# A fused graph network block: adjacency loads on another queue, products placed ahead of two barriers, and two pieces of TensorE work reordered

## The chip, the cores and the metric

The kernel runs on one of the eight cores of one Trainium2 chip. The time is the device time of one execution in microseconds (us). Five engines work side by side and meet through semaphores: TensorE (PE; its weight loads are listed as PEld), VectorE (DVE), ScalarE (ACT), GpSimd (POOL) and SyncE (SP), which here issues most of the DMAs. Rows with a small q (SPq, POOLq) are the sequencers of these engines.

## The reference

One block on 1250 nodes with 1024 features and 20000 edges, in float32. Cut to what is computed:

```python
xn = layernorm(x)
# graph: two layers of mean aggregation, W of 1024 x 1024
h   = relu(xn @ W_self0 + mean_of_neighbours(xn) @ W_neigh0 + b0)
gnn =      h  @ W_self1 + mean_of_neighbours(h)  @ W_neigh1 + b1
# linear attention: 16 heads of 64, 256 features a head
q, k, v = split(xn @ w_qkv)
fm = lambda z: exp(z @ proj - max(z @ proj))
kv, k_sum = sum_t(fm(k) * v), sum_t(fm(k))
mix = (fm(q) @ kv / (fm(q) @ k_sum + 1e-6)) @ w_out + b_out
x = x + gnn + mix
# 1024 -> 512 -> 1024 with quantized weights and activations
x = x + bit_linear(silu(conv1d(bit_linear(layernorm(x), w1))), w2)
```

## The kernel before

**Stages.** The program is a row of five stages: nodes, sage0 (first graph layer), attention, sage1 (second graph layer) and tail (output projection of the attention, the sum, and the feed-forward part). Each stage is a block in which every engine has its own instruction stream. At its end each engine has a drain instruction and then meets the others at a barrier; the next stage starts for all engines together. The three barriers that matter here are recorded under the lines of their stages: L739 between sage0 and attention, L1106 between attention and sage1, L1719 between sage1 and tail.

**Products.** A float32 product is made of three passes: operands are split into a high part and the rest, and hi x hi, hi x lo and lo x hi are summed in a PSUM bank (L144 to L146 in exact_product; L1567 to L1569 for the key and query projections of attention; L1646 to L1648 for the fill products). The 1024 inputs are eight chunks of 128 (KC), so one output tile takes 24 matmuls. Nodes are ten row tiles of 125 (NT, M), or three column tiles of 418, 418 and 414 (CT). Weight panels of sage1 are 256 columns wide (PW). The splits are made by GpSimd (L1246 for wk_hi, L1264 for v_hi), ScalarE (L2236 in the tail) and VectorE (L1446 for wk_lo, L2380 in the tail).

**Sage0.** Its last TensorE work is a sum over the adjacency (L1077, L1079). The key weights of attention's first head pair, next_hi and next_lo, have already been split there. They lie in the buffer that the trace names graph_wide.

**Attention.** It goes over eight head pairs (HP). TensorE first computes the three key tiles of pair 0: gemm("k", 0, 0, 24) on the split weights of sage0. Then, for each pair, come projections on the feature matrix (L1581), the feature exponentials on ScalarE (L1335) after a maximum on VectorE (L1457), the sum of keys and values (which needs raw_v, split at L1264), the queries, and in multiply(hp, s), s = 0 to 4, the product of two row tiles of queries with the sum. For each s GpSimd splits the result into att_hi (L1256) and att_lo (L1258), and SyncE stores both parts to DRAM (L1200, L1201). att_hi and att_lo have one buffer each: the cast of step n + 1 waits until the stores of step n have landed. SyncE's order is written out by hand: load_w, load_p, load_v of the coming pair, then stores. For the first pair, raw_v is loaded after the barrier, behind the query weights and proj.

**Last queries.** In the last head pair TensorE has no further keys to project. In their place it computes fill(t) for t = 0 to 5 (FILL): the product of row tile t of the first layer's output with the first neighbour panel of sage1 (late_wn_hi, late_wn_lo, split at L1526), into the two ps_g banks. EARLY = 3 of these stand among the queries of steps 2, 3 and 4, one half before multiply(hp, s - 2) and one half behind it; the others come after the last multiply.

**Adjacency.** Sage1 reads the adjacency from DRAM in five pairs of row tiles, 1000 B a row and partition (late_adj). The first ADJ_EARLY = 2 pairs are loaded at the end of attention, by GpSimd, after the last split. spread_dma (L120, L121) cuts such a load into 112 and 13 partitions.

**Sage1 and tail.** Sage1 loops over four panels on TensorE and leaves behind the first half of the split output weights (freed_out_first), and the attention's result for row tiles 0 and 1 (freed_o_even, later_o_odd). The tail's TensorE then makes product(t, i), row tile t by column half i of 512, in the order (0,0), (1,0), (0,1), (1,1), (2,0) and so on, in two PSUM banks in turn. VectorE's add (L2389) empties a bank into x. The second half of the weights is split at the start of the tail: its last quarter, raw3, is loaded by GpSimd as its first instruction (L2078), then split by ScalarE and VectorE into late_out_second.

**PSUM.** Each stage before allocates its own banks: ps_p in sage0 and sage1, ps_g in attention, ps_x in the tail.

## Time and profile before

| | |
|---|---|
| median of 3 runs | 1477.09 us (1476.67 to 1480.19) |
| the profiled execution | 1474.94 us |
| its span in the trace | 1473.1 us |
| TensorE busy | 1409.8 us, 96% of the span |
| VectorE, ScalarE, GpSimd busy | 753.0, 605.8, 311.5 us |
| mean granted TensorE clock | 0.989 of full speed |

All times of rows come from that one execution and count from the start of its span. A window's row gives for each engine the busy time in the stretch and the number of instructions; a timeline's row gives the start, the length, the engine, the line, the operation with its tiles, and in brackets how long the engine stood idle before and what released it. A granted clock of 1.00 is the upper of the clock's two levels, 2.4 GHz, and about 0.5 the lower, 1.2 GHz.

### The profile page before, as it was taken

The numbers are of one execution on the slowest core, as the hardware profiler recorded it, in microseconds if no ns is written. First come the engines' busy times: TensorE is split into PE (matmuls) and PEld (weight loads), VectorE is DVE, ScalarE is ACT, GpSimd is POOL, SyncE is SP. The second block draws the span as 40 slices with busy tenths as digits, with TensorE's granted clock in tenths as the row PEclk, the third lists the DMA queues.
The fourth block names the chain that finished last, engine by engine and source line by source line (L and its number), as shares of the span: only waits on it lengthen the run. The fifth ranks groups of instructions, "written<-read, shape, count | busy, mean of one in ns | idle before, by whom it ended". The sixth has DMA issues, their size and how long they took to land. (4 is left out here: it accounts for less than half of the span.)

```text
span 1473.1 us, 25239 instructions
## 1 busy us (share of the span) xinstructions
PE 1409.8 (96%) x9776; PEld 1338.7 (91%) x9778; DVE 753.0 (51%) x1523; ACT 605.8 (41%) x1334; POOL 311.5 (21%) x349
## 2 busy tenths in 40 slices
PE   6999999999999899999999999859999999999996
PEld 5899999999999899999999999859999999977774
DVE  7687562131413366766766766612231223267787
ACT  3388421121322466766766766511111212214444
POOL 2011000000000337448358356220000000000012
PEclk9999999999999999999999999979999999999999
DMA  9241632232413502212212203666031222473313
GB/s 241 46 100 34 214 108 77 78 107 73 141 56 103 147 8 82 64 33 82 61 36 82 61 18 125 216 174 175 22 97 32 85 70 60 131 224 99 84 57 112
DMA packets 138930, 140.39 MB, mean 95 GB/s; under 512 B 41177, under 2 KB 126083, under 8 KB 138446
## 3 DMA queue, kind: packets, MB, share of 16 engines
q1 hardware_dynamic: 133707, 119.93, 27.7%
q0 software_dynamic: 5120, 19.06, 4.5%
q8 instruction: 68, 1.11, 0.3%
q14 instruction: 35, 0.29, 0.1%
HBM read 94.77 MB, written 44.19 MB: 94 GB/s over the span
## 5 line engine op out<-in xcount | busy, mean ns | idle before, releaser
L1335 ACT ACTIVATE att_feat<-att_ps_z,att_neg_max 125x256 f32<-125x256 f32 x320 | 132.9, 479 | 98.5 <-DVE att_neg_max L1457 52.3
L1457 DVE TENSOR_REDUCE att_neg_max<-att_ps_z 125x2 f32<-125x512 f32 x160 | 103.3, 683 | 55.1 <-PE att_ps_z L1582 54.1
L1278 POOL TENSOR_TENSOR att_k_lo<-att_feat,att_k_hi 125x512 fp32r<-125x512 f32 x80 | 108.4, 1373 | 5.2 <-ACT att_k_hi L1344 2.0
L1933 PE MATMUL sage_ps_a<-late_p,late_adj 125*125 125x256 f32 x400 | 96.5, 281 | 0.0
L1935 PE MATMUL sage_ps_a<-late_p,late_adj 125*125 125x256 f32 x400 | 96.4, 281 | 0.0
L1847 ACT ACTIVATE sage_mean<-sage_ps_a,all_inv_col 125x256 f32<-125x256 f32 x40 | 19.0, 476 | 183.0 <-PE sage_ps_a L1935 183.0
L144 PE MATMUL sage_ps_p<-late_wn_hi,turned_hi 128*125 128x256 f32 x272 | 77.4, 285 | 15.5 <-DVEq L1907 15.5
L144 PE MATMUL sage_ps_s<-late_ws_hi,turned_hi 128*125 128x256 f32 x320 | 90.0, 281 | 1.8 <-DVE sage_mid L1894 1.4
L144 PE MATMUL sage_ps_p<-graph_wide_hi,turned_hi 128*125 128x256 f32 x320 | 89.8, 281 | 0.7 <-PEq L157 0.7
L145 PE MATMUL sage_ps_p<-graph_wide_lo,turned_hi 128*125 128x256 f32 x320 | 89.8, 281 | 0.0
L145 PE MATMUL sage_ps_s<-late_ws_lo,turned_hi 128*125 128x256 f32 x320 | 89.8, 281 | 0.0
L146 PE MATMUL sage_ps_s<-late_ws_hi,turned_lo 128*125 128x256 f32 x320 | 89.7, 280 | 0.0
L146 PE MATMUL sage_ps_p<-graph_wide_hi,turned_lo 128*125 128x256 f32 x320 | 89.7, 280 | 0.0
L1079 PE MATMUL sage_ps_n<-graph_adj,sage_p_lo 125*128 125x418 f32 (+1 forms) x240 | 84.5, 352 | 0.0
L1077 PE MATMUL sage_ps_n<-graph_adj,sage_p_hi 125*128 125x418 f32 (+1 forms) x240 | 84.5, 352 | 0.0
L1264 POOL CAST att_v_hi<-att_raw_v 125x1280 fp32r<-125x1280 f32 x8 | 10.1, 1262 | 344.7 <-DMA att_raw_v<-v 338.9
L1889 DVE TENSOR_TENSOR sage_mean<-sage_mean,sage_x_in 125x256 f32<-125x256 f32 x40 | 17.1, 426 | 128.3 <-ACT sage_mean L1847 128.2
L145 PE MATMUL sage_ps_p<-late_wn_lo,turned_hi 128*125 128x256 f32 x272 | 76.9, 283 | 0.0
L146 PE MATMUL sage_ps_p<-late_wn_hi,turned_lo 128*125 128x256 f32 x272 | 76.9, 283 | 0.0
L1933 PEld LDWEIGHTS sage_ps_a<-late_p,late_adj 125*125 125x125 f32 x400 | 74.3, 186 | 0.0
L1935 PEld LDWEIGHTS sage_ps_a<-late_p,late_adj 125*125 125x125 f32 x400 | 74.3, 186 | 0.0
L1479 DVE TENSOR_TENSOR att_qf_lo<-att_ps_t,att_qf_hi 128x500 fp32r<-128x500 f32 x80 | 51.2, 674 | 37.9 <-ACT att_qf_hi L1369 37.9
(334 smaller groups left out, 4500.8 us busy)
## 6 DMA issues: line engine op xcount, KB each, us to landing
sage_raw_f<-in_L_ffn_w SPq DMA_DIRECT2D x16, 512.0 KB, 4.1
adj_dram<-graph_adj SPq DMA_DIRECT2D x1, 5468.8 KB
late_adj<-adj_dram POOLq DMA_DIRECT2D x5, 1093.8 KB, 9.1
att_raw_v<-v SPq DMA_DIRECT2D x8, 625.0 KB
oT_hi<-att_att_hi SPq DMA_DIRECT2D x40, 125.0 KB, 1.7
oT_lo<-att_att_lo SPq DMA_DIRECT2D x40, 125.0 KB, 1.9
sage_x_in<-in_x SPq DMA_DIRECT2D x40, 125.0 KB
mid<-sage_mid SPq DMA_DIRECT2D x40, 125.0 KB
```

The costliest lines, as they stand in the source:

```text
L144: pe.matmul(out, lh, rh, start=first, stop=False)
L145: pe.matmul(out, lh, rl, start=False, stop=False)
L146: last = pe.matmul(out, ll, rh, start=False, stop=final)
L1077: pe.matmul(ps_n[t][:, 0:WIDTH[t]], p_hi[0:M, a, at], adj[0:M, a, cols(t)], start=(a == 0), stop=False)
L1079: last = pe.matmul(ps_n[t][:, 0:WIDTH[t]], p_lo[0:M, a, at], adj[0:M, a, cols(t)], start=False, stop=(a == NT - 1))
L1278: nc.gpsimd.tensor_tensor(k_lo[0:M, t % 2, :], feat[0:M, t % 2, :], k_hi[0:M, t % 2, :].bitcast(F32), ALU.subtract).then_inc(k_ready, 1)
L1335: last = nc.scalar.activation(feat[0:M, t % 2, h * NF:(h + 1) * NF], ps_z[t % 2][0:M, h * NF:(h + 1) * NF], ACT.Exp, bias=neg_max[0:M, t % ...
L1457: nc.vector.tensor_reduce(neg_max[0:M, t % 2, :], ps_z[t % 2][0:M, :].rearrange("p (h f) -> p h f", h=2), AX_X, ALU.max, negate=True).then ...
L1479: nc.vector.tensor_tensor(qf_lo[:, n % 2, :, half(t)], ps_t[t % 2][:, 0:4 * M].rearrange("p (c n) -> p c n", n=M), qf_hi[:, n % 2, :, half ...
L1847: nc.scalar.activation(mean[0:M, t % 2, :], ps_a[t % 2][0:M, 0:PW], ACT.Copy, scale=inv_col[0:M, t:t + 1]).then_inc(mean_ready, 1)
L1933: pe.matmul(ps_a[t % 2][0:M, 0:PW], adj[0:M, t // 2, a, of(t)], p_hi[a], start=(a == 0), stop=False)
L1935: last = pe.matmul(ps_a[t % 2][0:M, 0:PW], adj[0:M, t // 2, a, of(t)], p_lo[a], start=False, stop=(a == NT - 1))
```

## The change

**Two kept banks.** Two PSUM banks are now allocated once, in program(), and sage0's ps_p, attention's ps_g, sage1's ps_p and the tail's ps_x are all these two (the trace will name them kept). What one stage leaves in them the next one can read.

**Sage0 to attention.** Sage0's TensorE ends with the first of the three key tiles of pair 0, 24 matmuls into the second kept bank; it waits for next_ready, a new semaphore at the end of the split of next_lo. Attention starts its keys at the second tile.

**Sage1 to tail.** Sage1's TensorE ends with product(0, 0) of the tail, 24 matmuls into the first kept bank. It waits for the split weights and the loads of o, which sage1 itself made already. The tail starts at product(1, 0).

**Adjacency.** The loads of the first two pairs are issued by SyncE, behind the stores of steps 0 and 1 of the last head pair and ahead of those of steps 2, 3 and 4; they wait until all projections are done (z_done). GpSimd has no such load any more.

**Last queries.** The first half of fill 0 stands behind multiply(7, 0) in place of before it. Fill 3 is split: a half before multiply(7, 3), which was straight behind the last turned queries, and a half between multiply(7, 3) and multiply(7, 4).

```diff
@@ stage_sage0 @@
-        ps_p = [m.bank(f"ps_p{i}") for i in range(2)]
+        ps_p = kept_banks
...
+            pe.wait_ge(next_ready, 1)
+            for k in range(KC):
+                out = ps_p[1][:, 0:WIDTH[0]]
+                pe.matmul(out, next_hi[:, k, :], xT_hi[:, k, cols(0)], start=(k == 0), stop=False)
+                pe.matmul(out, next_hi[:, k, :], xT_lo[:, k, cols(0)], start=False, stop=False)
+                pe.matmul(out, next_lo[:, k, :], xT_hi[:, k, cols(0)], start=False, stop=(k == KC - 1))
@@ stage_attention, SyncE @@
+            sp.wait_ge(z_done, HP * 2 * NT)
+            for i in range(ADJ_EARLY):
+                spread_dma(sp, adj[:, i, :, :].bitcast(F32), adj_dram[:, :, 2 * i * M:2 * (i + 1) * M], adj_in[i])
             for s in (2, 3, 4):
                 store(HP - 1, s)
@@ stage_attention, GpSimd @@
-            pool.wait_ge(z_done, HP * 2 * NT)
-            pool.wait_ge(g_done["q"], HP * CT)
-            for i in range(ADJ_EARLY):
-                spread_dma(pool, adj[:, i, :, :].bitcast(F32), adj_dram[:, :, 2 * i * M:2 * (i + 1) * M], adj_in[i])
@@ stage_attention, TensorE @@
-                        elif s >= STEPS - EARLY:
+                        elif s > STEPS - EARLY:
                             fill(s - (STEPS - EARLY), 0, KC // 2)
...
                     elif s >= STEPS - EARLY:
+                        if s == STEPS - EARLY:
+                            fill(0, 0, KC // 2)
                         fill(s - (STEPS - EARLY), KC // 2, KC)
...
-            gemm("k", 0, 0, CT * KC, start_up=True)
+            pe.sem_inc(g_done["k"], 1)
+            gemm("k", 0, KC, (CT - 1) * KC, start_up=True)
...
+            fill(EARLY, 0, KC // 2)
             multiply(HP - 1, 3)
+            fill(EARLY, KC // 2, KC)
             multiply(HP - 1, 4)
-            for t in range(EARLY, FILL):
+            for t in range(EARLY + 1, FILL):
                 fill(t, 0, KC)
@@ stage_sage1 @@
+            pe.wait_ge(out_ready, 2)
+            pe.wait_ge(o_in, 64)
+            exact_product(pe, ps_p[0][0:M, :].rearrange("p (a n) -> p a n", n=PW),
+                          [(o_first[0][:, 0, k, :], o_first[0][:, 1, k, :], out_parts[:, :, 0, k, :], out_parts[:, :, 1, k, :])
+                           for k in range(KC)])
@@ stage_tail @@
-            product(0, 0)
+            pe.sem_inc(x_done, 1)
             product(1, 0)
```

**Where the instructions now stand.** SyncE at the end of attention, before: the last reloads of the first layer's output (turned), and then the stores of the last head pair, of which the first pair of rows is shown and four more like it follow.

```order
L1234 DMA turned_lo<-hT_lo 128x8x418
L1234 DMA turned_hi<-hT_hi 128x8x414
L1234 DMA turned_lo<-hT_lo 128x8x414
L1200 DMA oT_hi<-att_att_hi 128x250
L1201 DMA oT_lo<-att_att_lo 128x250
```

GpSimd at the same place, before: the last multiplication, cast and split of the attention's result, and behind them the adjacency loads (the first pair is shown, the second is alike).

```order
L1253 TENSOR_TENSOR att_att<-att_num,att_den 128x250
L1256 CAST att_att_hi<-att_att 128x250
L1258 TENSOR_TENSOR att_att_lo<-att_att,att_att_hi 128x250
L120 DMA late_adj<-adj_dram 112x10x250
L121 DMA late_adj<-adj_dram 13x10x250
```

SyncE, after: the stores of step 1, both adjacency pairs, the first store of step 2.

```order
L1207 DMA oT_hi<-att_att_hi 128x250
L1208 DMA oT_lo<-att_att_lo 128x250
L120 DMA late_adj<-adj_dram 112x10x250
L121 DMA late_adj<-adj_dram 13x10x250
L120 DMA late_adj<-adj_dram 112x10x250
L121 DMA late_adj<-adj_dram 13x10x250
L1207 DMA oT_hi<-att_att_hi 128x250
```

So the four loads have moved from the end of GpSimd's stream to a place in SyncE's, ahead of six stores.

TensorE around the first barrier (L739), before: the last sum over the adjacency, the barrier's branch, the first key projection.

```order
L1077 MATMUL sage_ps_n<-graph_adj,sage_p_hi 128x414
L1079 MATMUL sage_ps_n<-graph_adj,sage_p_lo 128x414
L739 UNCONDITIONAL_BRANCH
L1555 UNCONDITIONAL_BRANCH
L1567 MATMUL att_ps_g<-turned_hi,graph_wide_hi 128x418
L1568 MATMUL att_ps_g<-turned_lo,graph_wide_hi 128x418
L1569 MATMUL att_ps_g<-turned_hi,graph_wide_lo 128x418
```

TensorE there, after: the same last sum, now followed by the projection's first matmuls.

```order
L1078 MATMUL sage_ps_n<-graph_adj,sage_p_hi 128x414
L1080 MATMUL sage_ps_n<-graph_adj,sage_p_lo 128x414
L1088 MATMUL kept<-turned_hi,graph_wide_hi 128x418
L1089 MATMUL kept<-turned_lo,graph_wide_hi 128x418
L1090 MATMUL kept<-turned_hi,graph_wide_lo 128x418
```

And the end of these 24 matmuls, the barrier, and what follows it.

```order
L1089 MATMUL kept<-turned_lo,graph_wide_hi 128x418
L1090 MATMUL kept<-turned_hi,graph_wide_lo 128x418
L739 UNCONDITIONAL_BRANCH
L1561 UNCONDITIONAL_BRANCH
L1573 MATMUL kept<-turned_hi,graph_wide_hi 128x418
L1574 MATMUL kept<-turned_lo,graph_wide_hi 128x418
L1575 MATMUL kept<-turned_hi,graph_wide_lo 128x418
```

One of three key tiles has moved to the other side of the barrier; the other two follow it.

TensorE around the third barrier (L1719 before, L1731 after), before: the loop's end, the barrier's branch, product(0, 0).

```order
L1941 COMPARE_AND_BRANCH
L1719 UNCONDITIONAL_BRANCH
L2095 UNCONDITIONAL_BRANCH
L144 MATMUL tail_ps_x<-freed_out_first,freed_o_even 125x512
L145 MATMUL tail_ps_x<-freed_out_first,freed_o_even 125x512
L146 MATMUL tail_ps_x<-freed_out_first,freed_o_even 125x512
```

TensorE there, after: the loop's end is followed by product(0, 0).

```order
L1953 REGISTER_ALU
L1953 COMPARE_AND_BRANCH
L144 MATMUL kept<-freed_out_first,freed_o_even 125x512
L145 MATMUL kept<-freed_out_first,freed_o_even 125x512
L146 MATMUL kept<-freed_out_first,freed_o_even 125x512
```

The last of its 24 matmuls then stands ahead of the barrier, and product(1, 0), on later_o_odd, behind it.

```order
L146 MATMUL kept<-freed_out_first,freed_o_even 125x512
L1731 UNCONDITIONAL_BRANCH
L2112 UNCONDITIONAL_BRANCH
L144 MATMUL kept<-freed_out_first,later_o_odd 125x512
L145 MATMUL kept<-freed_out_first,later_o_odd 125x512
L146 MATMUL kept<-freed_out_first,later_o_odd 125x512
```

The whole product has changed sides; nothing else did.

## Rows read from the trace of the kernel before

**Rows 1.** The page's first part: busy time, share of the span, instructions
```profile
PE 1409.8 (96%) x9776; PEld 1338.7 (91%) x9778; DVE 753.0 (51%) x1523; ACT 605.8 (41%) x1334; POOL 311.5 (21%) x349
```

**Rows 2.** TensorE waits, 905-960 and 960-1285: who <- whom: us, times, longest
```profile
PE att_ps_g L1646 <- DVE late_wn_lo L1526: 2.2, 1, 2.2
PE att_ps_o L144 <- ACT att_den L1381: 1.7, 1, 1.7
PE sage_ps_p L144 <- DVEq L1907: 15.5, 1, 15.5
```

**Rows 3.** Sequencers at attention's end (L1106): ns min/median/max, first to last start
```profile
L1106 SPq DRAIN  x1: 7/7/7, 958.5 to 958.5; - x1
L1106 POOLq DRAIN  x1: 14412/14412/14412, 958.7 to 958.7; - x1
L1106 DVEq DRAIN  x1: 458/458/458, 958.8 to 958.8; - x1
```

**Rows 4.** Timeline, GpSimd, 905-1006: start us, length us, instruction [idle <-releaser]
```profile
952.66 0.39 POOL L1256 CAST att_att_hi<-att_att 128x250 fp32r<-128x250 f32 x1 [1.48 <-DMA oT_lo<-att_att_lo]
957.36 0.95 POOL L120 DMA_DIRECT2D late_adj<-adj_dram  x1
959.83 0.60 POOL L121 DMA_DIRECT2D late_adj<-adj_dram  x1
```

**Rows 5.** Timeline, SyncE's queue, 905-1006
```profile
946.05 0.32 SPq L1200 DMA_DIRECT2D oT_hi<-att_att_hi  x1
950.34 0.32 SPq L1200 DMA_DIRECT2D oT_hi<-att_att_hi  x1
957.81 0.43 SPq L1201 DMA_DIRECT2D oT_lo<-att_att_lo  x1
```

**Rows 6.** Windows: us, PE, PEld, DVE, ACT, POOL, PEclk, DMA share, GB/s
```profile
482.20:486.00 3.80, 3.80 (x12) 3.62 (x13) 0.00 (x0) 0.30 (x1) 0.00 (x0) 0.55 0.78 212
486.00:497.40 11.40, 11.40 (x62) 11.25 (x61) 4.19 (x6) 3.39 (x6) 2.89 (x2) 1.00 0.81 212
912.00:930.00 18.00, 13.75 (x94) 12.48 (x93) 9.80 (x16) 9.36 (x26) 5.03 (x5) 0.91 1.05 381
960.00:972.50 12.50, 0.00 (x0) 0.00 (x0) 0.00 (x0) 0.00 (x0) 0.42 (x1) 0.52 0.85 193
1004.00:1009.00 5.00, 5.00 (x45) 5.00 (x44) 1.22 (x3) 0.43 (x1) 1.11 (x2) 1.00 1.11 337
```

**Rows 7.** Sequencers at the first graph layer's end (L739)
```profile
L739 PEldq DRAIN  x1: 3588/3588/3588, 474.5 to 474.5; - x1
L739 SPq DRAIN  x1: 7/7/7, 481.2 to 481.2; - x1
```

**Rows 8.** Timelines, 482-503: TensorE, GpSimd, VectorE, in order of time
```profile
482.19 0.46 PE L1567 MATMUL att_ps_g<-turned_hi,graph_wide_hi 128*128 128x418 f32 x1 [4.18 <-PEq L1700]
494.42 1.26 POOL L1264 CAST att_v_hi<-att_raw_v 125x1280 fp32r<-125x1280 f32 x1 [338.92 <-DMA att_raw_v<-v]
498.43 1.04 POOL L1246 CAST att_wk_hi<-att_raw_k 128x1024 fp32r<-128x1024 f32 x1
499.52 1.23 DVE L1446 TENSOR_TENSOR att_wk_lo<-att_raw_k,att_wk_hi 128x1024 fp32r<-128x1024 f32 x1
502.40 0.38 PE L1581 MATMUL att_ps_z<-att_pj_hi,att_kT 128*125 128x256 f32 x1 [0.86 <-ACT att_feat L1335]
```

**Rows 9.** Timelines, 1285-1298: TensorE, then ScalarE and VectorE
```profile
1285.05 0.76 PE L144 MATMUL tail_ps_x<-freed_out_first,freed_o_even 128*125 128x512 f32 x1 [2.37 <-PEq L1719]
1292.09 0.39 PE L144 MATMUL tail_ps_x<-freed_out_first,later_o_odd 128*125 128x512 f32 x1
1297.67 0.39 PE L144 MATMUL tail_ps_x<-late_out_second,freed_o_even 128*125 128x512 f32 x1
1291.42 1.91 ACT L2236 CAST late_out_second<-tail_raw 128x2048 fp32r<-128x2048 f32 x1 [3.12 <-DMA tail_raw<-in_L_mix_w_out]
1295.84 0.69 DVE L2389 TENSOR_TENSOR tail_x<-tail_ps_x,tail_x 125x512 f32<-125x512 f32 x1
```

More of the change, by code:

```diff
@@ L791, in stage_sage0 @@
         next_hi_ready = m.sem("next_hi_ready")
+        next_ready = m.sem("next_ready")
         f_in = m.sem("f_in")
@@ L1000, in _ @@
                     dve.wait_ge(next_hi_ready, 1)
-                    nc.vector.tensor_tensor(next_lo, next_raw, next_hi.bitcast(F32), ALU.subtract)
+                    nc.vector.tensor_tensor(next_lo, next_raw, next_hi.bitcast(F32), ALU.subtract).then_inc(next_ready, 1)
                     for t in range(CT):
@@ L1099, in stage_attention @@
                     hT_hi_dram, hT_lo_dram, next_raw, w_next, wn_hi, wn_lo, p_parts, v_out, h_out, k_first, adj,
-                    adj_dram):
+                    adj_dram, kept_banks):
     with ExitStack() as stack:
@@ L1132, in stage_attention @@
         att = space.sb("att", [P, PAIR], F32)
-        ps_g = [m.psum(f"ps_g{i}", [P, BANK]) for i in range(2)]
+        ps_g = kept_banks
         ps_z = [m.psum(f"ps_z{i}", [P, BANK]) for i in range(2)]
@@ L1725, in stage_sage1 @@
         x_in = space.sb("x_in", [P, 2, PW], F32)
-        ps_p = [m.bank(f"ps_p{i}") for i in range(2)]
+        ps_p = kept_banks
         ps_a = [m.bank(f"ps_a{i}") for i in range(2)]
@@ L1985, in stage_tail @@
         spare = rest.sb("spare", [P, 2], F32)
-        ps_x = [m.bank(f"ps_x{i}") for i in range(2)]
+        ps_x = kept_banks
         ps_h = [m.bank(f"ps_h{i}") for i in range(2)]
@@ L2533, in _, with program @@
             both_halves(9)
-def program(nc, x, edges, W_self0, W_neigh0, b0, W_self1, W_neigh1, b1, w_qkv, w_out, b_out, proj,
+def program(nc, stack, x, edges, W_self0, W_neigh0, b0, W_self1, W_neigh1, b1, w_qkv, w_out, b_out, proj,
             ffn_w1T, ffn_conv_w, ffn_conv_b, ffn_w2T, out):
@@ L2564, in program @@
                 xT_hi, xT_lo, adj, x_all, wide, v_dram)
+    kept_banks = [stack.enter_context(nc.psum_tensor(f"kept{i}", [P, BANK], F32)) for i in range(2)]
     sage0, h_out, k_first = stage_sage0(
         nc, Space(nc, "sage0", graph.at), nodes, W_neigh0, W_self0, b0, ffn_w1T, ffn_w2T, xT_hi, xT_lo, adj, adj_dram,
-        wide, inv_col, ident, ones_r, unit_w, hT_hi, hT_lo, w1T_dram, w2T_dram, w_qkv[:, D:2 * D])
+        wide, inv_col, ident, ones_r, unit_w, hT_hi, hT_lo, w1T_dram, w2T_dram, w_qkv[:, D:2 * D], kept_banks)
     later = Space(nc, "later", turned.at)
@@ L2620 @@
     out = nc.dram_tensor("out", (N, D), F32, kind="ExternalOutput").ap()
-    program(nc, *args, out)
+    with ExitStack() as stack:
+        program(nc, stack, *args, out)
     run = run_bass_kernel_spmd(nc, [arrays], core_ids=[0])
```

12 lines of the change are left out of this document (6 added, 6 removed).

## The prediction

> **What bounds the kernel now.** I read the page's first part, then TensorE's waits, then what ends each of them. PE is busy nearly all the time [rows 1]; its long waits stand where one stage ends and the next begins. The list of waits from the end of attention onwards has one of 15.5 us at the first product of the second graph layer, beside waits of 2.2 and 1.7 us among the last queries [rows 2]. The sequencers' rows at that stage end say why: every engine drains and then meets the others; SyncE's drain takes 7 ns and VectorE's ends at 959.3, but GpSimd's lasts 14.4 us, to 973.1 [rows 3]. GpSimd had just issued the four loads of the first two adjacency pairs, from 957.36 to 960.4 [rows 4]; its drain ends when their data have landed. SyncE drains in 7 ns although its last store was issued at 957.81, ended only by 958.24 and needs some 2 us to land [rows 3, 5]. So a transfer in flight holds the barrier when GpSimd issued it, and not when SyncE did.
>
> **Attention to second layer: loads on SyncE.** The 14.4 us drain goes. What is late next? SyncE's order is now: stores of step 1, the four loads, stores of steps 2, 3 and 4. att_hi and att_lo have one buffer, so GpSimd makes step n+1 only when the stores of step n have landed. That chain is visible: stores issued at 950.34, GpSimd goes on at 952.66 [rows 4, 5], which is 2.3 us; from there to SyncE's last issue, at 958.24, are 5.6 us, and 0.3 more to its drain at 958.5 [rows 3].
>
> The loads hold 2.5 MB (125 partitions x 10 x 1000 B, twice). They are issued behind the step-1 stores: 946.05 + 0.8, less 1.4 for the reordering below, so 945.4 (their other condition, all 160 projections done, is true earlier). Their pace on SyncE's queue is not in the trace. Nearest rows: 337 GB/s in a stretch with 1 KB pieces on that queue, 381 GB/s in one with 1.7 KB pieces, 193 GB/s for these same pieces from GpSimd [rows 6]. I take 337, since queue and piece size are nearest: 7.4 us. I assume that the step-2 stores, on the same queue, land behind the loads: 945.4 + 7.4 + 2.3 = 955.1. Then 5.9 us to SyncE's drain and 0.15 to the release: 961.2 in place of 973.3, **a gain of 12.1**. Ends: at 381 GB/s 13; at 193 GB/s 6.6 (13 us of loading, stores landed at 960.7, release 966.7); if the stores pass the loads, VectorE is last, at about 958, a gain of 15.2. PE restarts after several idle us either way, so I count no difference in its clock there.
>
> A page speaks against this edit. The Trainium skill, DMA: Bandwidth & Descriptors, section "Issuing engines are not separate DMA queues", says that all issuing engines share the same 16 DMA engines and that issuing elsewhere saves only issue time. What it would make here is the rival "issue time only" below. The trace agrees that the data take as long from anywhere; it does not agree that issue time is all, since the 14.4 us are a drain.
>
> **Last queries: two reorderings.** The first half of fill 0 waits 2.2 us for late_wn_lo; behind it stand the products of step 0, whose inputs are ready. Swapped, those 12 matmuls (about 0.12 us each: 45 in 5.0 us [rows 6]) run in 1.4 us of that wait and 0.75 us of it remain. The second: fill 3 is split around the products of step 3, so that 1.4 us of it lie in the 1.7 us wait for att_den. On PE that would be 2 to 3 us. But PE is not the last to arrive there: after the change SyncE's stores are. Only the first counts, in that the step-1 stores come 1.4 us earlier; that is in the sum above. Price of the second: nothing, under that cover; without it a gain of at most 1.7.
>
> **First layer to attention: 24 products before the barrier.** PE's last sum ends at 478.06 and the others arrive at 481.2 [rows 7]; PE resumes at 482.19, idle for 4.18 [rows 8]. The 24 matmuls (about 0.19 us each, 62 in 11.4 us [rows 6]) take 4.6 us, to 482.65. PE now arrives last and the release moves from 481.2 to 482.65, **1.45 later for everybody**. In return PE has 24 fewer products behind it. Does that help? The first work that needs anything else is the third projection, at 502.40, where PE already waits 0.86 us for a feature [rows 8]. Back along that chain: the feature waits for VectorE's maximum, which stands behind late wk_lo at 499.52, which needs GpSimd's wk_hi (498.43 + 1.04 = 499.47), which follows the split of raw_v, which starts when raw_v lands, at 494.42 [rows 8]. raw_v is loaded by SyncE after the barrier. So that chain moves by the whole 1.45, and PE only waits longer. **A loss of 1.4.** The wait grows from 0.86 to about 2.4 us (PE also stops before the third tile, for ScalarE and VectorE to empty the first), and such waits cost clock: after the 4.18 us the granted clock was 0.55, near 1.2 GHz, and 12 matmuls took the 3.8 us of 20 [rows 6]; waits of 2.2 and 1.7 us among the last queries show no such loss. Half a chance of 1.4 us makes **2.1**; ends 1.4 and 2.9. A gain is excluded as long as raw_v's chain ends last.
>
> **Second layer to tail: 24 products before the barrier.** Here PE's sums end at 1282.7 and it resumes at 1285.05, idle for 2.37. A product of 24 takes 5.58 us warm (1292.09 to 1297.67) and 7.04 us for the first one, cold (1285.05 to 1292.09) [rows 9]. Carried, it ends at 1288.26; the release moves from 1284.9 to 1288.4, 3.45 later. After it PE has one product (5.6 us) instead of two before it needs the first VectorE addition, for product (0,1). That addition comes at 1295.84 + 0.69, behind both splits of the second weight half; the last quarter is loaded by GpSimd after the barrier, split by ScalarE from 1291.42, when it has landed, and then by VectorE [rows 9]: release + 11.6. Before, PE's two products covered this (12.7 us); now they end at 1294.1, and product (0,1) starts at 1300.1, not 1297.67: **2.4 later**. PE stands for 6 us, longer than the 2.37 and 4.18 us after which it ran at half clock, so I add 1.8 (between 1.46, the cost of the cold product above, and 2.2): **4.2**. Ends: 2.4 with no clock loss, 6 if the x loads of SyncE, no longer held by the late stores, also slow the quarter by 1 to 2 us. What follows (the load of o for row tile 2, the next products, normalization) hangs on the end of product (0,1), so nothing gives it back.
>
> **Sum.** -12.1 + 2.1 + 4.2 = -5.8. The profiled execution took 1474.94 us (span 1473.1): 1469.1. The median of the three timed runs is 2.15 above it, 1477.09: 1471.3.
>
> **Rivals.**
> - *Products free at both barriers.* If raw_v and the last weight quarter came early, the change would gain 4.6 - 1.45 = 3.1 and 1292.09 - 1288.5 = 3.6 there: -18.8, 1458.3. For: PE idles in both places. Against: the chains above. 0.07.
> - *Stores pass the loads.* Gain 15.2 at the middle barrier: -8.9, 1468.2. For: a store is small. Against: one queue. 0.14.
> - *Loads at GpSimd's pace.* 193 GB/s: -6.6 + 6.3, 1476.8. For: the same pieces. Against: 337 and 381 on SyncE's queue. 0.12.
> - *Dearer restarts.* The losses at their upper ends, 2.9 and 6: -3.2, 1473.9. 0.12.
> - *Issue time only* (the page's rule; the edit then does not do what it says): the release moves by GpSimd's issue alone, 957.36 to 960.43, 3.1: +3.2, 1480.3. Against: the 7 ns drain. 0.05.
> - *Slower: the loads crawl.* raw_v, 0.64 MB over 125 partitions on SyncE's queue, has landed 13.2 us after the release [rows 7, 8], which may be as slow as 48 GB/s. At that pace the 2.5 MB need 52 us and hold the single-buffered stores: release near 1006, time 1516. It decides from about 190 GB/s down: there the middle gain falls under 6.3 and the kernel is slower than before. Against: the loads are cut into 112 and 13 partitions, and ran at 193 so cut. 0.05. The Trainium skill, same page, section "Why a DMA increments its semaphore by 16 and not by 1", has the number of engines divide the partition count, which would leave 125 partitions few of them and 112 all; no run here shows the count, but it would make this rival rarer.
>
> **How the numbers follow.** The forecast has 0.45, with an own range of 1468.5 to 1474. A measurement tells about 0.3%, 4.4 us. Of the 0.45 I put 0.09 within it; with the free products and the passing stores, faster is 0.36 + 0.07 + 0.14 = 0.57. Same is 0.09 + 0.12 + 0.12 + 0.03 of issue time only = 0.36; slower 0.02 + 0.05 = 0.07. The range leaves out the free products below and the two last rivals above: 1465.5 to 1477.
>
> **What would show it.** GpSimd's drain at the middle barrier falls from 14.4 us to under 0.1, and PE's wait there from 15.5 to about 5; GpSimd's cast for step 3 waits 5 us or so for a store. PE resumes about 1.5 us later at the first barrier and waits longer at the third projection; behind the third barrier a wait of about 6 us stands before product (0,1). I am wrong if the stores land before the loads, if PE reaches the third projection later than its feature, or if the weight quarter comes sooner after the release.

## The result and the profile after

The changed kernel takes **1481.96 us** (median of nine runs, 1479.98 to 1487.59), the kernel before 1478.93 us (nine runs beside them, 1476.45 to 1480.19). The ratio is 1.0028 [1.0015, 1.0041]: 4.1 us slower, where 5.8 us faster was forecast; the time lies above the range. The profiled execution of the changed kernel took 1484.35 us (span 1482.5), 9.4 us more than the one of before, so that pair shows a larger difference than the medians.

The page's first part, for [rows 1]: TensorE is as busy as it was, to 0.3%.

```profile
PE 1413.3 (95%) x9776; PEld 1341.2 (90%) x9778; DVE 752.2 (51%) x1523; ACT 605.9 (41%) x1334; POOL 308.5 (21%) x345
```

Reading the same event in both traces gives the account by stage. Line numbers have moved: the three barriers are now L739, L1113 and L1731, the bank's name is kept.

| event | before | after | later by | of it in this stretch |
|---|---|---|---|---|
| last sum of the first layer ends | 478.0 | 478.9 | 0.9 | +0.9 (two executions; nothing is changed up to here) |
| first sum of keys and values starts | 505.4 | 509.1 | 3.7 | +2.8 (first barrier) |
| middle barrier opens | 973.3 | 970.4 | -2.9 | -6.6 |
| last sum of the second layer ends | 1282.7 | 1280.7 | -2.0 | +0.9 |
| product (1,1) of the tail starts | 1303.3 | 1312.8 | 9.5 | **+11.5 (third barrier)** |
| end of the span | 1473.1 | 1482.5 | 9.4 | -0.1 |

TensorE's waits after, in three stretches around the barriers (who <- whom: us in total, times, longest), for [rows 2] and the idle times in [rows 8, 9]:

```profile
PE att_ps_z L1587 <- ACT att_feat L1341: 3.9, 1, 3.9
PE kept L1573 <- DVE att_kT L1458: 2.9, 1, 2.9
PE kept L1573 <- PEq L739: 1.2, 1, 1.2
...
PE kept L144 <- DVEq L1919: 9.8, 1, 9.8
PE kept L1652 <- DVE late_p L1537: 0.9, 1, 0.9
PE att_ps_o L144 <- ACT att_den L1387: 0.3, 1, 0.3
...
PE kept L144 <- DVE tail_x L2406: 12.0, 1, 12.0
```

**The middle barrier** gained about half of what was forecast: TensorE's wait fell from 15.5 to 9.8 us. The sequencers there, for [rows 3] (duration in ns, start):

```profile
L1113 DVEq DRAIN  x1: 458/458/458, 961.5 to 961.5; - x1
L1113 POOLq DRAIN  x1: 822/822/822, 968.3 to 968.3; - x1
L1113 SPq DRAIN  x1: 7/7/7, 970.2 to 970.2; - x1
```

GpSimd's long drain is gone, 0.8 us for 14.4, and SyncE is now the last to arrive. Its queue and GpSimd's timeline say why (start, length, instruction; in brackets the idle time before and its releaser), for [rows 4, 5]:

```profile
949.09 0.32 SPq L1207 DMA_DIRECT2D oT_hi<-att_att_hi  x1
949.45 0.47 SPq L1208 DMA_DIRECT2D oT_lo<-att_att_lo  x1
949.96 0.65 SPq L120 DMA_DIRECT2D late_adj<-adj_dram  x1
...
952.33 1.63 SPq L121 DMA_DIRECT2D late_adj<-adj_dram  x1
954.00 0.52 SPq L1207 DMA_DIRECT2D oT_hi<-att_att_hi  x1
954.57 0.60 SPq L1208 DMA_DIRECT2D oT_lo<-att_att_lo  x1
...
964.25 0.39 POOL L1266 CAST att_att_hi<-att_att 128x250 fp32r<-128x250 f32 x1 [9.16 <-DMA oT_lo<-att_att_lo]
```

The stores of step 2 are issued at 954.0 to 955.2, land at 964.2 behind the loads, and hold the single att_hi and att_lo: GpSimd stands for 9.16 us. From the first load's issue at 949.96 to this landing are 14.3 us, for the loads and the stores behind them; the forecast had 7.4 + 2.3. A window over them (us, then busy time of PE, PEld, DVE, ACT and POOL, granted clock, share of the DMA engines, GB/s), for [rows 6]; beside the 2.5 MB of the loads it holds 0.5 MB of stores:

```profile
950.00:964.20 14.20, 9.93 (x81) 9.37 (x79) 6.01 (x7) 4.07 (x11) 2.58 (x4) 1.00 0.93 211
```

**The third barrier** lost almost three times what was forecast (11.5 us in this pair of traces, for 4.2). Behind it the last weight quarter (tail_raw) and the rows of x (tail_x) are loaded. GpSimd and SyncE, first before, then after, where the two engines that wait for them (ScalarE and TensorE) are shown too:

```profile
1286.87 0.33 SPq L120 DMA_DIRECT2D tail_x<-mid  x1
1285.47 0.92 POOL L2078 DMA_DIRECT2D tail_raw<-in_L_mix_w_out  x1 [280.36 <-POOLq L1719]
1291.69 0.57 POOL L2080 DMA_DIRECT2D tail_w1T<-w1T  x1 [5.31 <-DMA tail_raw<-in_L_mix_w_out]
```

```profile
1286.58 0.33 SPq L120 DMA_DIRECT2D tail_x<-mid  x1
1286.97 0.92 POOL L2095 DMA_DIRECT2D tail_raw<-in_L_mix_w_out  x1 [284.76 <-POOLq L1731]
1299.59 0.57 POOL L2097 DMA_DIRECT2D tail_w1T<-w1T  x1 [11.71 <-DMA tail_raw<-in_L_mix_w_out]
1299.32 1.90 ACT L2253 CAST late_out_second<-tail_raw 128x2048 fp32r<-128x2048 f32 x1 [9.50 <-DMA tail_raw<-in_L_mix_w_out]
1304.57 0.76 PE L144 MATMUL kept<-late_out_second,freed_o_even 128*125 128x512 f32 x1 [12.03 <-DVE tail_x L2406]
```

Before, the x loads follow the quarter by 1.40 us; after, they are 0.39 us ahead of it. The quarter is split from 12.35 us after its issue on (1299.32), before from 5.95 us after (1291.42, [rows 9]): **6.4 us** that the prediction did not have. Product (0,1) then starts at 1304.57, 18.2 us behind the release (12.8 before), and takes 8.2 us in place of 5.6, at a granted clock of 0.50 in its first 4 us, the lower level, after those 12 us of waiting:

```profile
1304.57:1308.57 4.00, 4.00 (x10) 3.10 (x11) 1.97 (x3) 0.00 (x0) 0.00 (x0) 0.50 0.52 207
```

### The profile page after: what moved, and what is told of

Same layout as the page of the kernel before. It is cut to its first block and busy times, and to the rows that moved or that the text cites. A ratio compares the mean times of both kernels' runs of the same rounds, so it can differ in the third digit from the quotient of the medians.

```text
span 1482.5 us, 25241 instructions
## 1 busy us (share of the span) xinstructions
PE 1413.3 (95%) x9776; PEld 1341.2 (90%) x9778; DVE 752.2 (51%) x1523; ACT 605.9 (41%) x1334; POOL 308.5 (21%) x345
## 3 DMA queue, kind: packets, MB, share of 16 engines
q8 instruction: 68, 1.11, 0.3%
## 5 line engine op out<-in xcount | busy, mean ns | idle before, releaser
L144 PE MATMUL kept<-graph_wide_hi,turned_hi 128*125 128x256 f32 x320 | 89.8, 281 | 0.7 <-PEq L157 0.7
L145 PE MATMUL kept<-graph_wide_lo,turned_hi 128*125 128x256 f32 x320 | 89.8, 281 | 0.0
L146 PE MATMUL kept<-graph_wide_hi,turned_lo 128*125 128x256 f32 x320 | 89.7, 280 | 0.0
L144 PE MATMUL kept<-late_wn_hi,turned_hi 128*125 128x256 f32 x272 | 77.6, 285 | 9.8 <-DVEq L1919 9.8
L1274 POOL CAST att_v_hi<-att_raw_v 125x1280 fp32r<-125x1280 f32 x8 | 10.1, 1262 | 347.0 <-DMA att_raw_v<-v 340.8
L146 PE MATMUL kept<-late_wn_hi,turned_lo 128*125 128x256 f32 x272 | 77.2, 284 | 0.0
L145 PE MATMUL kept<-late_wn_lo,turned_hi 128*125 128x256 f32 x272 | 77.2, 284 | 0.0
L1491 DVE RECIPROCAL att_den<-att_den 128x250 f32<-128x250 f32 x40 | 68.4, 1709 | 4.3 <-ACT att_den L1387 4.1
```

The source lines that it names most:

```text
L144: pe.matmul(out, lh, rh, start=first, stop=False)
L145: pe.matmul(out, lh, rl, start=False, stop=False)
L146: last = pe.matmul(out, ll, rh, start=False, stop=final)
L1491: nc.vector.reciprocal(den[:, n % 2, :], den[:, n % 2, :]).then_inc(inv_ready, 1)
```

## The experiments

The change has four parts that can be had apart: the loads on SyncE, the two reorderings, the product carried over the first barrier and the one over the third. Ratios are to the kernel before, run on the same chip, with 95% intervals; a part's us are its ratio's distance from 1, times 1478. All kernels of this section but one_pair_gpsimd also have the two kept banks, which were not measured by themselves.

### Which part costs what

The product over the third barrier alone, and the change without it:

```diff
 # carry_tail_only: before, with these lines; all_but_carry_tail: after, without them
+            pe.wait_ge(out_ready, 2)
+            pe.wait_ge(o_in, 64)
+            exact_product(pe, ps_p[0] ..., o_first[0], out_parts)   # product(0, 0)
```

> The kernel before with one part of the change alone: product (0,0) of the tail computed by TensorE ahead of the third barrier. Theory (transfer): SyncE no longer ends the second layer last, so its loads of x are issued before GpSimd's load of the last weight quarter (raw3) has started to move, and that quarter lands some 12 us after its issue in place of 6; product (0,1) then waits some 12 us and TensorE restarts at half clock: 9 to 11.5 us slower than before. Rival (later barrier alone): raw3 takes 6 us as before and the loss is the later release and the restart, 4 to 5 us slower, with a wait of about 6 us.

> The changed kernel with product (0,0) of the tail back behind the third barrier; the rest of the change stays. Theory (transfer): what is left is a loss of 2.9 us at the first barrier and a gain of 6.6 us at the middle one, so 3 to 4 us faster than before. Rival (later barrier alone): the third barrier cost only 4 to 5 of what the changed kernel lost, so this one is within 1 us of before.

carry_tail_only: **1.0068 [1.0055, 1.0082], +10.1 us**. all_but_carry_tail: **0.9944 [0.9931, 0.9958], -8.3 us**, more than the 3 to 4 expected: that sum was made from one pair of traces, and the runs below give the first barrier a smaller loss and the middle one a larger gain. The first one's trace, GpSimd and TensorE:

```profile
1305.15 0.57 POOL L2087 DMA_DIRECT2D tail_w1T<-w1T  x1 [11.66 <-DMA tail_raw<-in_L_mix_w_out]
1310.12 0.76 PE L144 MATMUL kept<-late_out_second,freed_o_even 128*125 128x512 f32 x1 [12.01 <-DVE tail_x L2396]
```

The same 12.0 us as in the changed kernel, without its other three parts. So the loss sits in this part, and the other three together are a gain.

The product over the first barrier, alone, and the change without it:

```diff
 # carry_attention_only: before, with these lines; all_but_carry_attention: after, without them
+            pe.wait_ge(next_ready, 1)
+            for k in range(KC):
+                ...   # first key tile, 24 matmuls, at the end of sage0
```

> The kernel before with the first key tile carried over the first barrier alone. As the two profiles read: the release 1.5 us later, TensorE's wait before the third projection 3 us longer, half clock behind it, 2 to 3 us slower than before. Rival: within 1 us of before, as the pairs of runs with and without it have it.

> The changed kernel with the first key tile back behind the first barrier; the rest of the change stays. If the carried tile costs what the two profiles show (2.9 us: a release 1.5 later, then a wait of 3.9 us and half clock), this is about 3 us faster than the changed kernel, 1 us slower than before. Rival: the carried tile costs nothing, the two profiles differ by chance there; then it is as slow as the changed kernel, about 4 us slower than before.

carry_attention_only: 1.0012 [1.0003, 1.0022], **+1.8 us**. all_but_carry_attention: 1.0018 [1.0009, 1.0027], 1.5 us below the whole change. A third pair with and without the tile, all_but_carry_tail and loads_and_order, differs by 0.3 us, less than its noise. So it is a small loss, of the forecast size (2.1) or less.

The loads with both reorderings, the loads alone, the reorderings alone (all three without carried products):

> The kernel before with the adjacency loads on SyncE and the two reorderings, and both products back behind their barriers. Theory: the loads take 13 us on SyncE's queue as on GpSimd's, and the single-buffered stores of step 2 land behind them, so the middle barrier gains 6.6 us and no more: 6 to 7 us faster than before. Rival (the prediction's size): 12 us faster, where the changed kernel lost the rest elsewhere.

> The kernel before with the adjacency loads on SyncE alone, no reordering, no carried product. Theory: the reorderings only bring the stores of step 1 some 1.4 us earlier, so this gains 1 to 2 us less than loads_and_order: 6.5 to 8 us faster than before. Rival: the reorderings are worth nothing, the gain is that of loads_and_order, 8.6.

> The kernel before with the two reorderings alone. Theory of the prediction (TensorE is not last at the middle barrier; the split of the last step, and with it GpSimd's loads, come 1 to 1.5 us earlier): 1 to 1.5 us faster than before. Rival (the reorderings are worth the 4 us by which loads_and_order and loads_only differ, since shorter waits among the last queries keep TensorE's clock up): 3 us or more faster than before.

loads_and_order: 0.9942 [0.9929, 0.9956], **-8.6 us**. loads_only: 0.9972 [0.9962, 0.9983], -4.1. order_only: 0.9982 [0.9973, 0.9991], -2.7. In loads_and_order the loads are issued at 945.48 (the prediction had 945.4), GpSimd's cast of step 3 waits 9.52 us, and the barrier opens at 965.9: the prediction had 961.2 at 337 GB/s and 966.7 at 193. The gain of 8.6 (some 2 either way) lies above its theory's 6 to 7 and well under the rival's 12; the 4.1 of loads_only lie under both of its forecasts (6.5 to 8, and 8.6).

The reorderings brought more than the 1.4 counted: with the loads beside them 4.5 us (loads_and_order against loads_only, some 2.5 either way). order_only's 2.7 has an interval from 1.3 to 4.0 and leaves theory and rival open. Before, GpSimd's last cast of att_hi ahead of the last head pair starts at 907.58 and the next one at 938.75, 31.2 us later. Without the reorderings the same two are 32.0, 33.0 and 31.9 us apart (carry_tail_only, loads_only, carry_attention_only); with them 29.0 in order_only, loads_and_order, all_but_carry_tail and all_but_carry_attention, and 29.9 in the changed kernel. TensorE has two waits of some length in that stretch, one of 1.4 us for att_feat and the one for late_wn_lo, 2.2 us without the reorderings and about 0.5 with them. The two waits and a window in the kernel before:

```profile
918.58 0.38 PE L1581 MATMUL att_ps_z<-att_pj_hi,att_qT 128*125 128x256 f32 x1 [1.40 <-ACT att_feat L1335]
927.67 0.38 PE L1646 MATMUL att_ps_g<-late_wn_hi,turned_hi 128*125 128x256 f32 x1 [2.19 <-DVE late_wn_lo L1526]
...
918.00:922.00 4.00, 3.42 (x18) 3.22 (x19) 1.63 (x3) 2.40 (x7) 0.51 (x1) 0.69 1.06 381
```

the second wait and a window in loads_only:

```profile
930.16 0.58 PE L1646 MATMUL kept<-late_wn_hi,turned_hi 128*125 128x256 f32 x1 [2.17 <-DVE late_wn_lo L1526]
...
930.00:934.00 4.00, 3.83 (x18) 3.84 (x19) 2.57 (x5) 2.52 (x6) 0.00 (x0) 0.50 1.07 383
```

and loads_and_order, whose work is some 3 us earlier:

```profile
922.00:926.00 4.00, 3.02 (x22) 2.62 (x23) 2.99 (x7) 2.24 (x8) 0.00 (x0) 1.00 1.06 384
926.00:930.00 4.00, 3.48 (x30) 3.28 (x29) 3.23 (x5) 2.01 (x5) 0.00 (x0) 1.00 1.06 380
```

All five profiled kernels without the reorderings have a stretch at the lower clock level there, but not behind the same wait. Four of them wait 2.2 us for late_wn_lo; behind that wait the clock is at the lower level in three (loads_only, carry_tail_only, carry_attention_only) and at 1.00 in the kernel before. With the reorderings ten of twelve stay at 1.00 throughout. The other stretches at the lower level stand behind the 1.4 us wait, which all seventeen have: in before and one_pair_gpsimd, and also in the changed kernel (0.50 from 926 to 930) and early_gpsimd. The 1.7 us wait for att_den, which the second reordering cuts to 0.3, comes later (948.21 in before); no lower level follows it before TensorE stops at the barrier, and it can't lengthen the distance between the two casts. So the 2 to 4 us of that distance belong to the first reordering: some 1.7 us of waiting, and in three kernels clock. The two were not run apart.

### Why the third barrier costs 10 and not 4

If the order of the two loads is the cause, putting the quarter first must give back some 6 us while the carried product stays. Two ways: the quarter on SyncE, ahead of the x loads; or the x loads held until the quarter is there.

```diff
 # quarter_first: after, with
+            sp.dma_start(raw3[:, :, :], panel(w_out, 3, PW)).then_inc(raw_in, 16)
             for i in range(2):
                 sp.wait_ge(mid_out[i], ...)
-            pool.dma_start(raw3[:, :, :], panel(w_out, 3, PW)).then_inc(raw_in, 16)
 # x_waits: after, with
+            sp.wait_ge(raw_in, 16)
             for t in range(3):
                 load_mid(t)
```

> The changed kernel with the load of the last weight quarter (raw3) issued by SyncE as the tail's first instruction, ahead of its loads of x, in place of by GpSimd. Theory (transfer: the x loads, ahead of raw3, hold it up): raw3 lands 5 to 6 us after its issue in place of 12.4, the wait before product (0,1) falls from 12 to about 5 us, and the kernel is 6 to 8 us faster than the changed one, 2 to 4 us faster than before. Rival (raw3 is slow for another reason, such as the last stores of the second layer): it still lands after 10 us or more, and the kernel is as slow as the changed one.

> The changed kernel with SyncE's loads of x held until raw3 has landed; raw3 stays with GpSimd. Theory (transfer): without the x loads beside it raw3 lands about 5 us after its issue, the wait before product (0,1) is about 6 us, 5 to 7 us faster than the changed kernel. Rival (GpSimd's queue itself is slow there): raw3 still takes 10 us or more, and with x behind it the kernel is slower than the changed one.

quarter_first: 0.9981 [0.9972, 0.9990], 6.9 us below the changed kernel. x_waits: 0.9997 [0.9987, 1.0007], 4.6 below it. The quarter in the two traces, quarter_first and then x_waits:

```profile
1286.48 0.41 SPq L2076 DMA_DIRECT2D tail_raw<-in_L_mix_w_out  x1
1291.87 1.90 ACT L2253 CAST late_out_second<-tail_raw 128x2048 fp32r<-128x2048 f32 x1 [2.08 <-DMA tail_raw<-in_L_mix_w_out]
1297.12 0.76 PE L144 MATMUL kept<-late_out_second,freed_o_even 128*125 128x512 f32 x1 [4.61 <-DVE tail_x L2406]
```

```profile
1284.68 0.92 POOL L2096 DMA_DIRECT2D tail_raw<-in_L_mix_w_out  x1 [284.38 <-POOLq L1731]
1290.32 1.90 ACT L2254 CAST late_out_second<-tail_raw 128x2048 fp32r<-128x2048 f32 x1 [2.79 <-DMA tail_raw<-in_L_mix_w_out]
1295.57 0.76 PE L144 MATMUL kept<-late_out_second,freed_o_even 128*125 128x512 f32 x1 [5.32 <-DVE tail_x L2407]
```

Its load takes 5.4 and 5.6 us again, on SyncE's queue or on GpSimd's, and the wait falls from 12.0 to 4.6 and 5.3 us: what slows it is the x loads' lead. What is left of the part, quarter_first against all_but_carry_tail, is 0.37% or 5.5 us, with some 2.4 either way; the 4.2 forecast for the part without this effect lie within.

### Can the adjacency loads be put where they cost nothing?

Six kernels load them at other places; all but the first have the reorderings, and all but the last no carried product. First, is GpSimd's drain the landing of its data? In the kernel before, one pair instead of two:

```diff
 # one_pair_gpsimd: before, with
-ADJ_EARLY = 2
+ADJ_EARLY = 1
```

> The kernel before with one early adjacency pair in place of two (the second is loaded by GpSimd in the second layer). If GpSimd's drain lasts until its own transfers have landed, it falls from 14.4 us to about 8, and the kernel is 5 to 6 us faster than before, as long as the second pair is there in time. Rival: the drain is a fixed cost after such an issue; it stays near 14 us, and the time does not change.

0.9994 [0.9982, 1.0006]. The drain, for [rows 3]:

```profile
L1106 POOLq DRAIN  x1: 9595/9595/9595, 958.5 to 958.5; - x1
```

and TensorE's waits there and behind it:

```profile
PE sage_ps_p L144 <- DVEq L1907: 9.7, 1, 9.7
PE sage_ps_s L144 <- DVE sage_mid L1894: 6.6, 1, 6.6
```

It ends at 968.1, and the last landing of the pair is recorded at 967.99; in the kernel before the two times are 973.1 and 972.9. So the drain lasts until the data are there. And yet the expected 5 to 6 us are not won: the 5.8 us saved at the barrier come back further on as a wait of 6.6 us for sage_mid, where before has one of 1.4. What holds sage_mid is a small load: VectorE, which makes it, waits for 125 KB of rows of x (sage_x_in). Before, and then with one pair:

```profile
1018.93 0.42 DVE L1885 TENSOR_TENSOR sage_x_in<-sage_x_in,sage_bias 125x256 f32<-125x256 f32 x1 [8.89 <-DMA sage_x_in<-in_x]
...
1019.41 0.42 DVE L1885 TENSOR_TENSOR sage_x_in<-sage_x_in,sage_bias 125x256 f32<-125x256 f32 x1 [14.15 <-DMA sage_x_in<-in_x]
```

These rows were asked for at 1006.09 and at 1001.37, behind two weight loads of 1 MB each, and came at the same time all the same. The second kernel has one more adjacency pair to load in this stage, which would account for it.

Then the loads wholly behind the barrier, on SyncE in sage1: between its other first loads, or after all of them, or one pair on each side.

```diff
 # loads_and_order, without the loads in attention, and in sage1's SyncE (<pair i>: the spread_dma of pair i):
             load_w("s", 0)
+            <pair 0>                                  # loads_next_stage
             for v, to in ((b_graph, bias), (b_out, bias2)):
                 sp.dma_start(to[:, :], ...)
             for t in range(2):
                 load_base(t, 0)
+            <pair 1>                                  # loads_next_stage
+            <pair 0>, <pair 1>                        # loads_last
+            <pair 1>, with pair 0 left in attention   # one_pair_each
 # loads_last and one_pair_each: GpSimd's three pairs each two sums later
-                if i > ADJ_EARLY:
-                    pool.wait_ge(agg_done, 2 * (i - ADJ_EARLY) - 1)
+                pool.wait_ge(agg_done, 2 * (i - ADJ_EARLY) + 1)
```

> The kernel with the adjacency loads on SyncE and the two reorderings, both products behind their barriers, and the loads not in attention any more but in the second layer, by SyncE: pair 0 behind the load of the first self weights, pair 1 behind the biases. Theory (the stores of steps 2 to 4 wait for the loads on their queue, and nothing else holds the middle barrier): the release comes at 958 to 959, 8 us earlier than with the loads in attention, and TensorE reaches its first sum over the adjacency some 16 us later, when pair 0 has landed: about 17 us faster than before. Rival: the loads are only late somewhere else; TensorE waits 5 us or more at its first sum or self product, and the gain stays at 9 to 12 us.

> The kernel loads_next_stage in another order: SyncE's first loads in the second layer are the self weights, the biases and the first rows of x, as in the kernel before, and then both early adjacency pairs; GpSimd's loads of pairs 2 to 4 wait for sums 1, 3 and 5. Theory (the middle barrier then waits for no transfer, and the biases are back at 8 us behind the release): TensorE waits under 2 us at the barrier and 1 to 3 us at its first sum, for pair 0: about 6 us faster than loads_and_order, 14 to 15 faster than before. Rival (the transfers of that stretch fill the DMA engines in any order): a new wait of 5 us or more at the first sums, and it is no faster than loads_and_order.

> As loads_last, but pair 0 is loaded by SyncE in attention, behind the stores of step 1, and pair 1 alone in the second layer. Theory (the stores of step 2 wait as long as the bytes ahead of them take, 13 us for two pairs): they now wait some 6 us, the release comes 5 to 6 us earlier than in loads_and_order, no wait at the first sum: 4 to 6 us faster than loads_and_order, 13 to 15 faster than before. Rival (transfers collide in any order): no faster than loads_and_order.

loads_next_stage: 0.9949 [0.9935, 0.9963]. loads_last: 0.9935 [0.9922, 0.9949]. one_pair_each: 0.9939 [0.9925, 0.9952]. TensorE's waits from the last queries on, first in loads_next_stage:

```profile
PE sage_ps_s L144 <- DVE sage_mid L1898: 11.3, 1, 11.3
...
PE kept L144 <- DVEq L1911: 1.6, 1, 1.6
```

and in loads_last:

```profile
PE sage_ps_s L144 <- DVE sage_mid L1897: 5.0, 1, 5.0
PE sage_ps_a L1936 <- DMA late_adj<-adj_dram: 4.5, 1, 4.5
...
PE kept L144 <- DVEq L1910: 1.6, 1, 1.6
```

The barrier itself now costs 1.6 us. The wait has moved: in loads_next_stage to sage_mid (11.3 us), for rows of x again, which SyncE asked for at 980.06:

```profile
1001.40 0.42 DVE L1889 TENSOR_TENSOR sage_x_in<-sage_x_in,sage_bias 125x256 f32<-125x256 f32 x1 [18.84 <-DMA sage_x_in<-in_x]
```

The DMA engines are full from this stage's first load to there (a mean share of 1.01 from 959 to 1001.4). In loads_last the wait has moved to the first sum over the adjacency (4.5) and again to sage_mid (5.0); in one_pair_each it is 4.8 at the barrier and 5.9 for sage_mid. So the rivals held: none of the three is clearly faster than loads_and_order, and the 7.5 us of loads_next_stage are less than even its rival had (9 to 12).

Last, the loads on GpSimd as before, but early: ahead of its split of step 0, when the last projection is done.

```diff
 # early_gpsimd: loads_and_order, without the loads on SyncE, and on GpSimd
+                    pool.wait_ge(z_done, HP * 2 * NT)
+                    for i in range(ADJ_EARLY):
+                        spread_dma(pool, adj[:, i, :, :] ..., adj_in[i])
                 for s in (0, 1):
                     split_att(hp, s)
 # early_gpsimd_carry: also product(0, 0) ahead of the third barrier, with raw3 loaded in sage1
+                    if last and t == 9:
+                        sp.wait_ge(agg_done, j * NT + 10)
+                        sp.dma_start(raw3[:, :, :], panel(w_out, 3, PW)).then_inc(raw3_in, 16)
```

> The two reorderings, both products behind their barriers, and the adjacency loads back on GpSimd, but ahead of its split of step 0 of the last head pair, where it stood idle for 18 us, in place of behind the split of step 4. Theory (a drain lasts until GpSimd's own transfers have landed, and SyncE's stores wait only for what is ahead on their own queue): the loads land near 951, GpSimd's drain is under 1 us, the stores of steps 1 to 4 land in about 2 us as in the kernel before, the release comes at 958 to 960: 13 to 15 us faster than before. Rival (the stores wait because the DMA engines are full, whatever the queue): stores of steps 0 and 1 take 5 us or more, the release comes at 963 or later, 8 to 10 us faster, no better than with the loads on SyncE.

> The kernel early_gpsimd with product (0,0) of the tail carried over the third barrier, and the last weight quarter loaded by SyncE ahead of that barrier, as soon as the last sum of the second layer has freed its buffer. Theory (the carried product only cost because the quarter came late): product (0,1) waits some 3 us for the splits, and this is within 1.5 us of early_gpsimd. Rival (the later release costs by itself): 3 us or more slower than early_gpsimd.

early_gpsimd: 0.9934 [0.9920, 0.9947]. early_gpsimd_carry: 0.9950 [0.9937, 0.9964]. The first one's GpSimd and SyncE's queue:

```profile
940.80 0.94 POOL L120 DMA_DIRECT2D late_adj<-adj_dram  x1 [19.40 <-PE att_ps_z L1582]
945.90 0.33 SPq L1201 DMA_DIRECT2D oT_hi<-att_att_hi  x1
946.28 0.44 SPq L1202 DMA_DIRECT2D oT_lo<-att_att_lo  x1
955.60 0.39 POOL L1257 CAST att_att_hi<-att_att 128x250 fp32r<-128x250 f32 x1 [8.85 <-DMA oT_lo<-att_att_lo]
```

and a window over its loads:

```profile
941.00:955.50 14.50, 14.13 (x120) 13.74 (x118) 8.39 (x10) 7.07 (x18) 5.45 (x8) 1.00 0.85 210
```

The pace is 210 GB/s, from SyncE it was 211, each with 0.5 MB of stores in the window: the issuing engine makes no difference to it here. And SyncE's stores, in another queue than the loads, took 9.7 us from their issue to GpSimd's next cast, where 2.3 were needed before [rows 4, 5]. So being in another queue did not let these stores pass the loads: the barrier opens at 969.0, and TensorE waits 6.0 us before a fill product (for late_p) and 2.7 at the barrier, as the rival had it. The Trainium skill, DMA: Bandwidth & Descriptors, section "Issuing engines are not separate DMA queues", says that transfers started by different engines run on the same 16 DMA engines and interleave there; these 9.7 us agree that the engines are shared, and say nothing of how the transfers interleave.

In early_gpsimd_carry the wait ahead of product (0,1) is 2.8 us, the quarter being there early, and the kernel is some 2 us slower than early_gpsimd, with intervals that overlap: even with the quarter early, the carried product shows no gain. Whether the later release still costs something stays open: 2 us lie between the theory's 1.5 and the rival's 3, with more noise than that.

The five placements with the reorderings and no carried product (loads_and_order among them) lie between 0.9934 and 0.9949: moving these 2.5 MB about moves the wait and hardly its size. The best, loads_last (1467.67 us) and early_gpsimd (1469.45), are 9.6 and 9.8 us faster than the kernel before, and so also faster than the changed one.

## Why the prediction was wrong

None of the signs that the prediction named for being wrong came up: they ask for other mechanisms, and what failed are sizes.

**Middle barrier: right mechanism, wrong pace.** That the drain goes (0.8 us are left, where under 0.1 was forecast), that SyncE is last then, and that the stores of step 2 land behind the loads all held. The step that failed is "I take 337, since queue and piece size are nearest". The row for these very loads, 193 GB/s, was the nearer one: the loads and the stores behind them took 14.3 us, and the gain of 6.6 us in the pair of traces is the lower end named. The likeliest case should have been the rival *loads at GpSimd's pace*. Neither the queue nor the piece size was the likeness that counts, since the 337 stood in a stretch with 1 KB pieces too: a DMA share of 0.93 goes with 211 GB/s here and 1.11 with that 337, so these transfers keep the engines busy for fewer bytes. Whether the cut into 112 and 13 partitions or something else in them does it, no run tells. The prediction also has the trace agree "that the data take as long from anywhere": no row of before showed that, the sum went against it, and the runs then bore it out for these loads (210 and 211).

**Reorderings: undersized.** 1.4 was counted; order_only measures 2.7 [1.3, 4.0], and with the loads beside them it is 4.5. No clock was counted for these waits: "waits of 2.2 and 1.7 us among the last queries show no such loss". That holds in the one execution that it was read from, but not in general: behind the same 2.2 us three of four kernels run at the lower level. And the window that it rested on, 18 us at a mean of 0.91 [rows 6], hid 4 us at 0.69 behind a wait of 1.4 us.

**First barrier: right.** The release moved by 1.5 us more than the last sum did, as worked out, and raw_v is split from 13.4 us behind it on (497.09; 13.2 before, [rows 7, 8]), so its chain ends last again; waits of 2.9 and 3.9 us follow, and a stretch at about half clock (0.58 from 504 to 508), where 2.1 us were forecast and 1.8 [0.4, 3.3] (alone) measured.

**Third barrier: the term that was mis-sized.** The release came 3.5 us later as worked out (5.75 us after the last sum in place of 2.2). The text had the mechanism that made it dear, "the x loads of SyncE, no longer held by the late stores, also slow the quarter by 1 to 2 us", as the upper end of the range. It is 6.4. The row that should have priced it: the quarter needs 5.95 us with a lead of 1.4 over the x loads [rows 9]; three x loads of 0.5 MB each that get ahead of its 1 MB cost, as an estimate at the quarter's own pace, up to 1.5 x 5.95 = 8.9 us, not 2. The clock then cost 2.6 us where 1.8 was put: 2.4 + 6.4 + 2.6 make 11.4 of the trace's 11.5; alone, by runs, 10.1 [8.1, 12.1].

**The sum.** Measured by parts: -8.6 (loads and reorderings) + 1.8 + 10.1 = +3.3; the whole measures +4.1 [2.2, 6.1]. So the parts add up within their noise (some 4 us); the kept banks are in all three kernels of this sum and once in the whole, so their cost would make the sum too large by twice itself, and 3.3 against 4.1 leaves them about nothing, with some 2 us either way. The error is 3.5 us at the middle barrier and 5.9 at the third. The one rival that comes near the measured time, *issue time only* at +3.2, does so by luck: it has a gain of 3.1 at the middle barrier (8.6 by the runs) and a loss of 4.2 at the third (10.1).

**Left open:** what decides whether a stretch at the lower clock level follows the 1.4 us wait among the last queries, as in four of seventeen profiled kernels; and the 0.9 us lost inside sage1, of which 0.8 are a longer wait for sage_mid (2.2 us for 1.4), for rows of x as above (VectorE's wait is 9.76 us for 8.89).

## What to carry to other kernels

Work put ahead of a barrier delays everything that the barrier releases, if its engine then arrives last; before moving it, list the loads issued behind it in their new order, since a bulk load that gets ahead by half a microsecond can double the time of the one that the path waits for. Price a transfer by a row of the same load, whichever engine issued it; when a bulk load was moved here, the small stores and loads beside it paid, in either queue, and the wait turned up where those were needed. Read the clock of the microseconds behind each short wait by itself, not in a window several times as long, and in more than one execution.

## What the runs showed of the hardware

- GpSimd's drain at a stage's end lasts until its own loads have landed: 14.4 us with 2.5 MB in flight, 9.6 with half. SyncE's takes 7 ns with stores in flight.
- The adjacency's loads, with 0.5 MB of stores beside them, move at 210 GB/s from GpSimd and 211 from SyncE.
- Rows of x, 125 KB, were there 12.8, 18.0 and 21.3 us after their issue (before, one_pair_gpsimd, loads_next_stage), with weights and adjacency pairs in flight.
- A load of 1 MB took 5.4 to 6.0 us with a head start of 0.5 us or more over 1.5 MB of others, and 12.35 us when it was issued 0.4 us behind the first of them, from another queue.
- Behind a wait of TensorE of 2.2 us the clock was at the lower level in three of four profiled kernels (0.50 from 930 to 934 in loads_only), behind one of 1.4 us in four of seventeen (0.69 from 918 to 922 in before), behind one of 0.5 us in none; [rows 6] with its mean of 0.91 did not tell.
